# When the blocks of weights are asked for, and when the first product block is taken, in a fused two-layer LoRA kernel

### What does this kernel compute?

```python
# layer 0: base product and a mixture of 8 experts of rank 16, top 2 of 8 by logits
base = einsum('btd,od->bto', x, W0)
logits = einsum('btd,ed->bte', x, Wr) + one_hot(language_ids) * 5.0
topw, topi = top_k(logits, 2)
gates = sum(one_hot(topi) * softmax(topw)[..., None], axis=-2)
h = einsum('btd,erd->bter', x, A)
x = x + base + 2.0 * einsum('bter,bte,eor->bto', h, gates, B)
# layer 1: base product and one of 5 low-rank pairs of rank 32 by labeler
base = einsum('bsi,oi->bso', x, W1)
low = einsum('bsi,bir->bsr', x, lora_A[labeler_index])
x = x + base + 0.5 * einsum('bsr,or->bso', low, lora_B_w)
```

### What does the change do?

Block 2 of the weights is asked for when block 1 is in (before: when the rest of block 0 was in), block 3 when block 2 is in (before: block 1). b0 and x follow block 3 without the wait for block 2 that stood between them. On ScalarE and VectorE the high and low parts of M and N's block j = 0 are made after two of the four blocks of x's first half, before the other two and A and Wr; before, all of those came first. TensorE's product of B with R waits for part a and part b of that block one at a time.

```diff
@@ sync @@
             sp.dma_start(lr_raw[:, 1, :], lr[0]).then_inc(lr_in[1], 16)
-            sp.wait_ge(rest_in, 16)
+            sp.wait_ge(lr_in[1], 16)
             sp.dma_start(lr_raw[:, 2, :], lr[1]).then_inc(lr_in[2], 16)
-            sp.wait_ge(lr_in[1], 16)
+            sp.wait_ge(lr_in[2], 16)
             sp.dma_start(lr_raw[:, 3, :], lr[2]).then_inc(lr_in[3], 16)
             sp.dma_start(b0_raw[:, :, :], b0).then_inc(b0_in, 16)
-            sp.wait_ge(lr_in[2], 16)
             for c in range(CH):
@@ scalar @@
-            x_half(0, range(K))
+            x_half(0, range(2))
+            mn_half(0)
+            x_half(0, range(2, K))
             act.wait_ge(aw_in, 16)
             hi(mn_hi[:, :, RW:D + NW], aw_raw[:, :, :], aw_hi_ok)
-            for j in range(K):
+            for j in range(1, K):
                 mn_half(j)
@@ vector @@
-            x_half(0, range(K))
-            dve.wait_ge(aw_hi_ok, 1)
-            lo(mn_lo[:, :, RW:D + NW], aw_raw[:, :, :], mn_hi[:, :, RW:D + NW], aw_lo_ok)
...
-            for j in range(K):
+            x_half(0, range(2))
+            mn_half(0)
+            x_half(0, range(2, K))
+            dve.wait_ge(aw_hi_ok, 1)
+            lo(mn_lo[:, :, RW:D + NW], aw_raw[:, :, :], mn_hi[:, :, RW:D + NW], aw_lo_ok)
+            for j in range(1, K):
                 mn_half(j)
@@ tensor @@
-            pe.wait_ge(mn_lo_ok, 2)
-            for to, part, done in ((a_bank(K), part_a, a_done), (b_bank(K), part_b, b_done)):
+            for n, (to, part, done) in enumerate(((a_bank(K), part_a, a_done), (b_bank(K), part_b, b_done))):
+                pe.wait_ge(mn_lo_ok, n + 1)
                 for k in range(K):
```

### Where does the old version spend its time?

One profiled execution on the slowest core, in us unless ns is written; L12 is line 12 of the kernel. 1 busy time (PEld: TensorE's weight loads), 2 busy tenths in 40 slices (PEclk: granted clock), 3 DMA queues, 4 the chain that ended last, 5 costly groups with the idle time before them and its releaser, 6 DMA issues.

```text
span 70.5 us, 1051 instructions
## 1 busy us (share of the span) xinstructions
PE 67.2 (95%) x385; PEld 60.5 (86%) x385; DVE 44.1 (63%) x116; ACT 27.9 (40%) x66; POOL 0.8 (1%) x8
## 2 busy tenths in 40 slices
PE   5999999999999999999999999999999999999950
PEld 2389999999999999999998888888898888889940
DVE  0086578899999920078919999995669995003200
ACT  5253756997999222233331600034260007006020
POOL 4000000000000000000000000000000000000000
PEclk9999999999999999999999999999999999999999
DMA  0989699999500000000035003500009600000932
GB/s 4 294 296 320 191 386 329 276 325 382 188 7 0 0 0 0 0 0 14 0 149 149 0 6 143 153 0 0 0 0 349 246 9 0 0 0 8 378 135 74
DMA packets 5157, 8.48 MB, mean 120 GB/s; under 512 B 704, under 2 KB 1984, under 8 KB 5152
## 3 DMA queue, kind: packets, MB, share of 16 engines
q1 hardware_dynamic: 4576, 8.15, 33.3%
q10 hardware_dynamic: 576, 0.26, 1.3%
HBM read 5.79 MB, written 2.62 MB: 119 GB/s over the span
## 4 chain that ended last, share of the span: by engine, by line
PE 95%; ACT 1%; issue 0%
PE ps L529 95%; ACT xy L335 1%
## 5 line engine op out<-in xcount | busy, mean ns | idle before, releaser
L529 PE MATMUL ps<-x_hi,mn_hi 128*128 128x512 f32 (+1 forms) x36 | 13.2, 367 | 0.0
L529 PE MATMUL ps<-x_lo,mn_hi 128*128 128x512 f32 (+1 forms) x36 | 13.2, 366 | 0.0
L529 PE MATMUL ps<-x_hi,mn_lo 128*128 128x512 f32 (+1 forms) x36 | 13.2, 365 | 0.0
L529 PE MATMUL ps<-mn_lo,x_hi 128*128 128x296 f32 x32 | 9.5, 298 | 0.0
L529 PE MATMUL ps<-mn_hi,x_lo 128*128 128x296 f32 x32 | 9.5, 298 | 0.0
L529 PE MATMUL ps<-mn_hi,x_hi 128*128 128x296 f32 x32 | 9.5, 298 | 0.0
L529 PE MATMUL ps<-r_hi,l_hi 128*128 128x288 f32 (+1 forms) x32 | 7.9, 339 | 0.0
L529 PEld LDWEIGHTS ps<-x_hi,mn_lo 128*128 128x128 f32 x36 | 6.8, 188 | 1.1
L529 PEld LDWEIGHTS ps<-x_lo,mn_hi 128*128 128x128 f32 x36 | 6.8, 188 | 1.1
L529 PEld LDWEIGHTS ps<-x_hi,mn_hi 128*128 128x128 f32 x36 | 6.8, 188 | 1.1
L529 PE MATMUL ps<-r_lo,l_hi 128*128 128x288 f32 (+1 forms) x32 | 7.6, 331 | 0.0
(11 more groups left out here) (74 smaller groups left out, 105.9 us busy)
## 6 DMA issues: line engine op xcount, KB each, us to landing
xy<-in_x SPq DMA_DIRECT2D x8, 256.0 KB, 4.4
out<-xy SPq DMA_DIRECT2D x7, 256.0 KB, 2.3
lr_raw<-in_lr SPq DMA_DIRECT2D x3, 592.0 KB, 5.0
hg_by_square<-hg_sq SPq DMA_DIRECT2D x2, 256.0 KB, 2.0
lr_raw<-in_lr0r SPq DMA_DIRECT2D x1, 320.0 KB, 3.3
lr_raw<-in_lr0f SPq DMA_DIRECT2D x1, 272.0 KB, 2.8
aw_raw<-in_aw SPq DMA_DIRECT2D x1, 272.0 KB, 4.3
b_raw<-in_b SPq DMA_DIRECT2D x1, 256.0 KB, 4.4
```

The source lines that it names most:

```text
L529: return nc.tensor.matmul(to, stationary, moving, start=start, stop=stop)
```

### How long did it take before?

| | |
|---|---|
| median of 3 runs | 72.25 us (72.03 to 72.97) |
| the profiled execution | 72.29 us, its span 70.5 us |
| PE busy | 67.2 us, 95% of the span, 385 matmuls |
| DVE busy | 44.1 us, 63% |
| ACT busy | 27.9 us, 40% |
| granted TensorE clock | 1.0 throughout |
| DMA | 8.48 MB, mean 120 GB/s; 276 to 386 GB/s in most slices of the first 18 us |

### What was predicted before the run?

The prediction took TensorE to bound the kernel: 72.25 us, plus 1.0 of waiting for block 3 and 0.1 for crowding on VectorE, gave 73.35 us, range 72.4 to 74.6.

### Faster or slower?

The edit cost 1.4% of the run time.

The changed kernel takes 73.58 us in the median of 6 runs (73.03 to 73.69), against 72.35 us (72.03 to 72.97) for the kernel before, measured beside it. The ratio is 1.0141, 95% interval 1.0095 to 1.0188: slower by 0.7 to 1.4 us. It is not the quotient of the two medians, which is 1.017 and lies inside the interval. Ratios leave out executions in a slower state, such as one of 96.89 us at a granted clock of 0.67 in the last kernel of the experiments. The profiled execution took 73.03 us, with a span of 71.3 us (before: 72.29 and 70.5); it is the quickest of the six, so its rows show a little less than the typical loss. The granted TensorE clock is 1.0 throughout, and TensorE's busy time is 67.2 us in both kernels: no work was added.

A forecast was written before the change was run, and what follows sets the result against it.

The forecast's parts named there:

- The bound: TensorE's matmuls from 0.77 to 68.00 us bound the kernel, so a transfer can only cost time here.
- When the blocks land: Input queue: block 1 in at 6.5 us, then about 3.8 us per block: block 2 at 10.3, block 3 at 14.1.
- From landing to product: Parts of block 3: high and right low parts 2.1 us after landing, left low part 0.65 more; ready at 16.8 to 16.9.
- The slack: TensorE at block 3, wanted at 15.86: 1.5 us slack spent, about 1.0 us waiting left; block 2 in time.
- The crowding behind block 3: VectorE: x, b0 and copies of M and N crowd behind block 3, taking most of 1.9 us slack; 0.1 us added.
- One rival: Transfers: blocks alone land in 3.2 us each, block 3 ready at 15.6, time stays 72.2 us; no separate chance given.
- The other: Transfers: x and b0 share block 3's bandwidth, delaying it another 0.7 us or more; 74 us and over; no separate chance given.

The follow-up runs named there:

- the last kernel of the experiments: Changed kernel with block 3 asked for right behind block 2, and block 1's low part made ahead of block 2's identity on VectorE: 72.37 us, ratio 0.9973.

### Why was the prediction right in its size and incomplete in its mechanism?

**The main cause.** The new requests bring block 3 of the weights in too late, and TensorE, which had no idle time before, waits for its parts. With the reordering alone the kernel took 72.15 us (ratio 0.9985), with the requests alone 74.39 (1.0270), with both 73.58 (1.0141). In the changed kernel's profile block 3 is in at 13.79 us, and TensorE can start on it 2.87 us later, at 16.66 in place of 15.99. This alone is enough: with block 1's low part made before VectorE's wait for block 2, the only wait left was 1.22 us in front of block 3, and the kernel took 73.34 us. With block 3 asked for another 1.3 us later it took 74.77.

A second gate stands ahead of this one. VectorE's order puts the identity for block 2, which waits for block 2's landing, ahead of the low part of block 1's left factor, which TensorE wants near 10.9 us (10.71 to 11.08 in the five kernels where nothing was late for it). With block 3 asked for early, together with block 2, the kernel still took 73.30 us, by a wait of 0.97 us at that low part. With both opened, and block 2 just as late (10.93), it took 72.37 us (ratio 0.9973). What this second gate would cost in the changed kernel by itself was not measured, as asking for block 3 beside block 2 also made block 2 later: in at 10.88, against 10.07 in the changed kernel and 10.31 to 10.69 in three others that ask for block 2 alone. In the three kernels where TensorE waited there, the product started 1.10 to 1.11 us after block 2's landing. An estimate from these figures (10.07 to 10.69, and 1.1, against 10.9) is 0.3 to 0.9 us. In the changed kernel's own profile nothing waited there.

**The bound (right).** The step was: TensorE sets the end, so a transfer can only cost. The chain before was its matmuls from 0.77 to 68.00 us; no kernel of the study was measurably faster, and in the changed kernel the last matmul ends at 68.75 with the same 67.2 us busy.

**When the blocks land (right in the sum, by two errors that cancel).** Predicted: block 1 in at 6.5 us, as block 2 is no longer beside it, and 3.8 us for a block asked for alone, so 10.3 and 14.1. The changed kernel's chain has 6.62, 10.07 and 13.77, by transfers of 3.44 and 3.68 us. The reason given for block 1 did not hold: five other kernels that asked for block 2 only when block 1 was in had block 1 in at 6.92 to 7.09 us, and three with block 2 in flight had it at 6.22, 6.95 and 7.00. Block 1 was put too early and the transfers too long. So 14.1 for block 3 lies between the 13.77 here and the 14.36 and 14.45 of two kernels with the same requests, which is luck in part. By the Trainium skill (DMA: Bandwidth & Descriptors, "Anatomy of one DMA") a transfer has a fixed part of about 2.0 us beside its bytes at 436 GB/s, a fit that the page makes for transfers issued by GpSimd; an estimate from it for 592 KB is 3.4 us. By that rule the trace agrees, though SyncE issues here: 3.37 to 3.63 us for block 2 over four kernels that asked for it alone, and 3.7 to 3.8 us for block 3, which has b0 and x right behind it.

**From landing to product (right).** Predicted 2.75 us to ready, and the last low part ended 2.72 us after the landing (16.51 against 13.79); TensorE started 0.15 later. With block 3 asked for another 1.3 us later, the time rose by 1.2 us; in the profiled executions landing and time both moved by 1.59 us: one for one.

**The slack (the incomplete step).** The prediction held that block 2 comes in time, since its first products start near 12.2 and its low parts are wanted later, and it gave all of the loss to block 3. It looked at what block 2's own products need and not at what stands behind its landing in VectorE's program. In the kernel before these rows tell it:

```profile
9.59 0.42 DVE L365 TENSOR_TENSOR lr_raw<-lr_raw,ident 128x256 f32<-128x256 f32 x1 [0.52 <-DMA lr_raw<-in_lr]
9.94 0.68 DVE L359 TENSOR_TENSOR l_lo<-lr_raw,l_hi 128x512 fp32r<-128x512 f32 x1
...
11.08 1.39 PE L529 MATMUL ps<-r_hi,l_lo 128*128 128x384 f32 x8
```

Block 1's low part starts only when block 2 has landed, and ends at 10.62, for a product at 11.08: a slack of 0.46 us, where the prediction reckoned with 1.5 us at block 3. A block 2 that lands at 10.9 in place of 9.59, as it did with block 3 asked for beside it, overdraws it by 0.85, and 0.97 us of waiting was measured. Block 2 at 10.07, as in the changed kernel's profile, just uses it up: the low part was ready at 11.13, and TensorE, 0.32 us late since block 0, wanted it at 11.40. So in that execution the prediction's path, block 3's landing, was the whole path; what it had wrong is that a late block 2 costs nothing. The sum came out, since two gates that follow each other do not add up: time lost at the first is time not lost at the second. With block 3 late and both kinds of gate in place under the old order of work, TensorE waited 0.73 us at block 1's low part and 0.29 at block 3; with the first gate opened, 1.22 us at block 3 in one piece. The Trainium skill (PSUM — Partial Sum Buffer, "Engine vs sequencer instructions") calls ScalarE's and VectorE's queues strict FIFO. By that rule a wait holds all that is behind it, and the trace agrees: with block 3 asked for early, VectorE stood idle for 1.77 us, to 10.90, before the identity of block 2, with the inputs of block 1's low part ready since 8.55.

**The crowding behind block 3 (right, and no charge).** The prediction added 0.1 us for x, b0 and the copies of M and N crowding on VectorE. In the changed kernel the last of those copies ends at 23.48, 0.5 us ahead of the weight load of the first narrow product at 23.98: the slack shrank from 1.9 us and nothing waited. The reordering is what keeps it so; with the new requests and the old order the product of B with R waited 0.54 us for its bank, and the kernel took 74.39 us. This was not in the prediction, which called the reordering a thing nobody waited for; that holds only with the old requests.

**The rivals.** One rival had no slowdown, by transfers of 3.2 us: they took 3.4 to 3.8. The other had a further 0.7 us, by sharing of bandwidth with b0 and x: block 3 took 3.68 us against 3.44 for block 2 alone, 0.24 us more.

### What carries over to other kernels?

When a transfer is moved to a later time, list what waits for its landing on each engine, and then all that stands behind those waits in the same engine's program: the slack is that of the first thing held up, which can belong to an earlier block. If undoing one cause leaves the time as it was, look for a second gate before the first is acquitted; only the run with both opened tells. Look also at whether the edit that opens one gate moves the other, as here, where asking for block 3 early made block 2 later. A chain of transfers, each asked for when the last is in, pays its dead time once a link (at least 1 us without a byte here), so it needs either a request ahead or slack of that size for each link.

### What did the runs show of the hardware that was not expected?

Requests in the same order did not take the same time. Block 2, 592 KB, was asked for at 4.4 to 4.5 us, with block 1 still under way and block 3 asked for at 7.0, in two kernels: it was in at 9.58 (5.1 us) in the kernel before and at 8.45 (4.0 us) in the kernel with the new order of work alone. With block 3 held back until block 2 was in, it took 3.6 us and was in at 7.94. Yet block 1, too, was in sooner there (6.22, against 6.95 and 7.00) before block 3 was asked for, so how much of the difference a later request makes is not shown.

With blocks 2 and 3 asked for together at 7.0 to 7.1 us, block 2 took 3.8 to 3.9 us in two kernels, against 3.37 to 3.63 alone: company asked for 0.4 us later cost it 0.2 to 0.5 us.
